# Attention blocks of a graph network turned by the DMA queue: 38 of 64 per layer before, 28 of 64 after

### What does this kernel compute?

```python
x = src
for l in range(L):                                   # L = 2
    q = ((x @ Wq[l].T + bq[l]) * scaling).reshape(n, H, DH)
    k = (x @ Wk[l].T).reshape(n, H, DH)
    v = (x @ Wv[l].T).reshape(n, H, DH)
    scores = jnp.einsum('ehd,ehd->eh', q[tgt], k[srcidx])
    m = jax.ops.segment_max(scores, tgt, num_segments=n)
    p = jnp.exp(scores - m[tgt])
    s = jax.ops.segment_sum(p, tgt, num_segments=n)
    w = p / (s[tgt] + 1e-16)
    agg = jax.ops.segment_sum(w[:, :, None] * v[srcidx], tgt, num_segments=n)
    attn = agg.reshape(n, D) @ Wo[l].T + bo[l]
    x = _batchnorm(x + attn, g1[l], beta1[l])
    ff = jax.nn.relu(x @ W1[l].T + b1[l]) @ W2[l].T + b2[l]
    x = _batchnorm(x + ff, g2[l], beta2[l])
```

### Which lines change?

Units 8, 12, 16, ... 44 of each layer (ten per layer, twenty in all) are turned instead of flipped. The wait before the FL buffers are used again after the attention is written for an even number of flips. The orders of steps on TensorE, ScalarE, VectorE and the DMA queue all follow from the list.

```diff
-FLIPS = [n for n in range(UNITS - 8) if n % 2 == 1 or n % 4 == 0 and 4 < n < 48]
+FLIPS = [n for n in range(UNITS - 8) if n % 2 == 1]
 FLIP_BUFFERS = 2
...
                 for r in range(FLIP_BUFFERS):
-                    act.wait_ge(blocks_out[r], 16 * (((l + 1) * len(FLIPS) + 1 - r) // FLIP_BUFFERS))
+                    act.wait_ge(blocks_out[r], 16 * (l + 1) * (len(FLIPS) // FLIP_BUFFERS))
```

### What did one profiled run look like?

How to read it: one execution, slowest core, us unless ns; L and a number is a source line. 1 busy time by engine, 2 the same in 40 slices (tenths; PEclk the granted TensorE clock), 3 DMA queues, 4 the chain that set the end, 5 groups by cost and what they waited for, 6 DMA issues and landing times.

```text
span 975.4 us, 15293 instructions
## 1 busy us (share of the span) xinstructions
PE 922.3 (95%) x5288; PEld 675.6 (69%) x5296; DVE 651.7 (67%) x1115; ACT 499.8 (51%) x787; POOL 251.8 (26%) x133
## 2 busy tenths in 40 slices
PE   5999999999999999999999999999999999999936
PEld 2745555788887886887677767777876776777634
DVE  4765757557868424527888876377388888745695
ACT  1655544554743422416656567436376666652464
POOL 2000000399963052130000019322201000572200
PEclk9999999999999999999999999999999999999969
DMA  9201010000200031035899996111069999830202
GB/s 324 98 1 43 5 40 23 1 1 1 87 1 11 1 130 44 14 125 161 285 289 286 290 284 212 44 44 44 1 197 303 286 296 288 253 106 14 85 1 87
DMA packets 73266, 117.13 MB, mean 120 GB/s; under 512 B 8876, under 2 KB 50028, under 8 KB 72686
## 3 DMA queue, kind: packets, MB, share of 16 engines
q1 hardware_dynamic: 69854, 114.08, 36.6%
q10 hardware_dynamic: 3344, 2.15, 0.7%
HBM read 70.07 MB, written 44.04 MB: 117 GB/s over the span
## 4 chain that ended last, share of the span: by engine, by line
PE 81%; DVE 7%; issue 3%; DMA 2%; ACT 2%; POOL 2%; SPq 1%; ACTq 0%; DVEq 0%; POOLq 0%
PE slots L1919 73%; PE slots L2006 8%; SPq L618 1%; POOL WL L731 1%; DMA W<-in_wkT 1%; DMA blocks<-FL 1%; POOL X L753 1%; DVE XT L1615 1%; DMA PT<-blocks 1%; DVE FL L1713 1%; DVE X L1804 1%; DVE XT L1652 0%; DVE PT L1870 0%; DVE SM L1781 0%; ACT KRR L1109 0%
## 5 line engine op out<-in xcount | busy, mean ns | idle before, releaser
L1919 PE MATMUL slots<-PT,XN 128*64 128x256 f32 x1024 | 117.6, 382 | 2.8 <-DMA PT<-blocks 2.7
L1919 PE MATMUL slots<-KS,QS 64*128 64x512 f32 x768 | 107.2, 406 | 5.6 <-DVE nm L1702 5.1
L1919 PEld LDWEIGHTS slots<-PT,XN 128*64 128x64 f32 x1024 | 72.8, 137 | 44.6 <-issue 14.2
L778 POOL TENSOR_TENSOR QS<-QF,QS 128x512 fp32r<-128x512 f32 x16 | 20.7, 1293 | 297.2 <-ACT QS L1059 297.2
L1043 ACT ACTIVATE SM<-SM,nm 128x1024 f32<-128x1024 f32 x64 | 73.3, 1145 | 45.1 <-DVE nm L1702 45.0
L1919 PEld LDWEIGHTS slots<-KS,QS 64*128 64x128 f32 x768 | 72.3, 184 | 28.0 <-issue 14.8
L1702 DVE CUSTOM_DVE_ANT_0 SM<-slots,MASK 128x1024 f32<-128x1024 f32 x64 | 75.4, 1213 | 11.8 <-PE slots L1919 11.7
L1043 ACT ACTIVATE PT<-PT,nm 128x1024 f32<-128x1024 f32 x64 | 73.4, 1146 | 14.2 <-DVE nm L1702 12.7
L1702 DVE CUSTOM_DVE_ANT_0 PT<-slots,MASK 128x1024 f32<-128x1024 f32 x64 | 75.2, 1212 | 4.2 <-PE slots L1919 4.1
L1919 PE MATMUL slots<-PT 128*128 128x512 bf16 (+3 forms) x384 | 76.0, 367 | 1.9 <-DVE PT L1534 0.9
L1919 PEld LDWEIGHTS slots<-PT 128*128 128x128 bf16 (+2 forms) x392 | 35.3, 115 | 45.4 <-DVE PT L1422 21.9
(11 more groups left out here) (432 smaller groups left out, 2206.1 us busy)
## 6 DMA issues: line engine op xcount, KB each, us to landing
blocks<-FL SPq DMA_DIRECT2D x76, 512.0 KB, 4.1
PT<-blocks SPq DMA_DIRECT2D x304, 128.0 KB, 3.6
X<-in_x SPq DMA_DIRECT2D x4, 512.0 KB, 11.6
W<-in_wout SPq DMA_DIRECT2D x2, 1024.0 KB, 6.3
W<-in_gq SPq DMA_DIRECT2D x2, 1024.0 KB, 5.1
W<-in_gk SPq DMA_DIRECT2D x2, 1024.0 KB, 5.2
spill<-X SPq DMA_DIRECT2D x4, 512.0 KB, 2.6
SXR<-XTR SPq DMA_DIRECT2D x1, 2048.0 KB, 8.5
```

Source lines behind the costliest of these rows:

```text
L778: nc.gpsimd.tensor_tensor(QS[:, j % 2, 1, :], QF[:], QS[:, j % 2, 0, :].bitcast(fp32), ALU.subtract).then_inc(q_split, 1)
L1919: return nc.tensor.matmul(o_, lhsT, rhs, start=start, stop=stop)
```

### What were the times without the change?

| | busy us | share of the span |
|---|---|---|
| TensorE matmuls (PE) | 922.3 | 95% |
| TensorE weight loads (PEld) | 675.6 | 69% |
| VectorE (DVE) | 651.7 | 67% |
| ScalarE (ACT) | 499.8 | 51% |
| GpSimd (POOL) | 251.8 | 26% |

### What was predicted before the run?

The prediction took both attention layers to be bound by TensorE. It summed 977.35 us + 19.4 us for twenty turned blocks - 3 us of returned waiting to about 994 us, with a range of 988 to 999 us.

### What happened to the run time?

The kernel now needs 1.6% more time.

The changed kernel took 994.25 us (median of four runs, 992.61 to 995.32) against 977.03 us (median of four, 976.1 to 980.31): ratio 1.0164, interval 1.0148 to 1.0180. The two medians differ by 17.2 us; the ratio gives 16.0 us, and its interval 14.5 to 17.6 us. The record holds fifteen executions of the changed kernel in all, with a median of 993.52 us. The forecast was 994 us. The profiled execution took 993.52 us, with a span of 991.6 us.

The account below looks back on a forecast made before the run.

Parts of the forecast that it names:

- The layers are bound by TensorE: Both attention layers: TensorE busy 19.95 and 20.00 us in 20 us windows, hardly waiting for the nearly full DMA.
- One block takes 0.97 us of TensorE, 19.4 us in all: Attention layers: each moved block's eight transposes take 0.97 us on TensorE's path; twenty blocks add 19.4 us.
- ScalarE's copies fit in its free time: Attention layers: a 1.03 us copy per block, 10.3 us per layer, fits ScalarE's free 7 to 8 of every 20 us.
- About 3 us of waiting comes back: TensorE's waits in both attention layers, 8.4 us in all (second layer estimated): about 3 us were to come back.
- The waits for the evacuation of scores: TensorE in the first attention layer: 2.6 us of waits, to shrink in part since VectorE has less ahead of them.
- the wait for the block should shrink with fewer transfers: TensorE in the first attention layer: 1.6 us of waiting for a returning block should shrink with fewer DMA transfers.
- The strongest other side, about 970 us: Attention loop really paced by VectorE and DMA; turns fill TensorE's hidden stalls, 8.4 us of waits go; faster: chance 0.04.

### Why was the prediction right?

**The main cause.** The kernel became slower because twenty 128x1024 blocks of attention weights, ten in each attention layer, moved onto TensorE, which sets the pace of both layers and was already busy for 19.95 and 20.00 us in two steady windows of 20 us. Before, they were transposed by VectorE and the DMA queue (a "flip"), which was hidden behind TensorE's work. Now each is transposed in eight parts by TensorE (a "turn"), and these take 1.02 us of its time. With 160 such transposes added to the kernel before, and everything else of it kept, the ratio was 1.0159; the change itself gave 1.0164 (977.03 to 994.25 us). With seven of eight transposes left out of the changed kernel, but its copies kept, the ratio fell to 1.0020.

**"The layers are bound by TensorE": held.** The steady period, from one multiplication with the values ("agg") to the next, four blocks on, grew from 10.85 to 11.87 us with the change. It stayed at 10.85 us when the twenty blocks were neither flipped nor turned, which freed VectorE and the DMA and gave TensorE nothing to do. A DMA share of 0.91 to 0.96 looked like a limit and was not one: without 18% of the kernel's bytes (117.1 to 96.1 MB) the time fell by 0.21% (0.06 to 0.36), and the period not at all. The Trainium skill, Perfetto Trace Analysis, section Identifying the Most-Contended Engine, warns that occupancy misleads for the DMA with its 16 engines; by that, the measurement agrees.

**"One block takes 0.97 us of TensorE, 19.4 us in all": right in kind, 5% small.** The price was read at a turn that follows a projection (505.89 to 506.86 us before). The new turns follow the agg matmuls and take 1.02 us there (490.70 to 491.72 us after), so the term is 20.4 us. The period confirms it: ten turns less the waits that went make the 8.7 and 9.1 us by which the two layers' turned parts grew. The trace does not say what makes the difference of 0.05 us.

**"ScalarE's copies fit in its free time": held.** Each copy still takes 1.02 us, and with the copies kept and one transpose left per block, the two layers and what lies between them grew by 4.8 us, which the single transposes explain (20 x 0.27 = 5.4 us, less 0.1 us of waits for blocks). Nothing is left for the copies or for the PSUM slots.

**"About 3 us of waiting comes back": the size nearly, the reason not.** What came back is 2.3 us, all of it from waits for blocks that return by DMA (2.7 to 0.4 us). The waits for the evacuation of scores, which were to shrink in part as VectorE has less to do, stayed at 5.1 us in ten waits. And "the wait for the block should shrink with fewer transfers" is the step that failed: with twenty flips gone and no transposes put in their place, these waits were 3.7 us. With one transpose per block in their place they were 2.6 us, with all eight (the change) 0.4, and with eight added and all flips kept 2.0. So fewer transfers alone did not shrink them; in these runs they are shorter the more TensorE has to do between the aggs. That TensorE then asks for a block later is a likely reason, which no run isolates. The kernel before waits for a block at only one agg per layer, the eleventh: 2.7 us in both layers together. With the flips gone and nothing in their place the same two waits are 2.6 us, and the other 1.1 us lie at aggs that did not wait before. Each of these sums comes from one profile and at most five waits, so small differences between them are weak evidence. Why the change comes down to 0.4 us was not isolated.

**The sum.** 20.4 - 2.3 = 18.1 us, and the two layers with what lies between them grew by 18.0 us (413.7 to 431.7). The medians differ by 17.2 us, the profiled spans by 16.2: outside that stretch, where the change does nothing, the profile after is 1.8 us shorter. In the profiles of the three experiments that outside part is shorter too, by 1.1 to 2.4 us, so it is rather the profile before that is long there; why was not looked for. The forecast of 994 us came from two terms, and both made it too low: the turns were priced 1.0 us too low, and the return was taken 0.7 us too high. Put right, they sum to 977.35 + 20.4 - 2.3 = 995.5 us. That the forecast still lies within 0.3 us of the measured 994.25 is luck: the time grew by less than the 18.1 us of the two terms (17.2 by the medians, 16.0 by the ratio), which hid most of the 1.7 us. The time falls short of the stretch in the experiments as well: with eight transposes per block added and the flips kept, the stretch grew by 20.1 us and the ratio gives 15.5; with one transpose left per block it was 4.8 and 2.0. What makes this difference is open, so the sizes are sure to a few microseconds only; the direction is not touched.

**The strongest other side, about 970 us, did not occur.** It needed stalls hidden in TensorE's full windows. Adding transposes that nobody waits for tests this: 160 of them lengthened the period by 11.89 - 10.85 = 1.04 us for each eight and took the kernel to 993.96 us, so there was no stall for them to fall into.

### What carries over to other kernels?

When work can run on either of two paths, price it on the engine that sets the pace in that stage, at the place in that engine's order where it will stand, and count relief elsewhere only where the pacing engine has a wait that names it. Here 24.7 us of VectorE work and about 21 MB of traffic were worth 2.1 us by the times and nothing in the steady period, and 20.4 us of TensorE work cost nearly their full length. To learn whether a full engine is really full, add work to it that nobody waits for and look at the steady period; to learn whether a busy neighbour matters, take its work away and look at the same period.

The Trainium skill, VectorE: DVE Perf Modes, section Rules for kernel authors, advises TensorE for a 128x128 transpose if a result in PSUM is acceptable. In this kernel the measurement goes the other way for the twenty blocks: the roundabout way by VectorE and DRAM is hidden, and TensorE's is not.

### What was not expected of the hardware?

A lone transpose of 128x128 on TensorE between other matmuls costs more than its share of a group: 0.26 us from its start to the next matmuls (477.74 to 478.00 us), where eight in a row take 1.02 us. The first thus costs about 0.26 and each of the other seven (1.02 - 0.26) / 7 = 0.11 us. The times agree roughly: with 140 transposes fewer the kernel took 14.1 us less, 0.10 us each.
